# A one-block vision tower with eight experts: outputs scattered per tile, weight loads in steps, a first chunk of two tiles, routing in another order

## The chip, the cores and the metric

One NeuronCore of a Trainium2 chip runs the whole kernel in one launch. The metric is the time of one launch on the device in microseconds (us). Its engines: TensorE (PE in the rows; PEld is its weight load), VectorE (DVE), ScalarE (ACT), GpSimd (POOL) and SyncE (SP, which only issues DMAs here). Each engine runs its own list of instructions in order; semaphores tie them.

## What is computed

The input is 32 images of 64x64x3; patches of 16x16 make 512 tokens of width 192. Everything is float32.

```python
h = patchify(x) @ W + b + pos_emb                    # 512 tokens x 192
h = layernorm(h + attention(h))                      # 12 heads of 16, over the 32 images of a patch
gates = softmax(h @ Wr + br); top_g, top_i = top_k(gates, 2)
out = 0
for e in range(8):
    w_e = sum(top_g * (top_i == e), -1)
    out += w_e[:, None] * (gelu(h @ W1[e] + b1[e]) @ W2[e] + b2[e])   # 192 -> 768 -> 192
h = layernorm(h + out)
```

## The kernel before, in words

**Stages.** The patch embedding, q, k, v, the attention in three units of scores (`scores(u)`, `values(i)`, `attend(u)`) and the projection come first. Then the layernorm gives `x1`, ScalarE splits off the high part `xs_hi` for the selecting matmuls, and VectorE makes `xs_lo`, the rest (L620, L622).

**Routing.** VectorE finds the two best experts of each token (L592 to L613, `chosen`). TensorE counts by matmuls (`count_rows`, L945): `rank` is a token's place in its expert's list, `total` the length of each list; one semaphore, `counted`, tells of both. Only the chosen pairs are computed: 1024 pairs are laid into tiles of 128 rows, one tile for each of the 8 experts and 7 more for what is over (`TILES` is 15). VectorE works out whose the 7 are (`whose_no`, L678), which row of which extra tile a token has (`over_row`, L688), and the slot of every pair in the 15 x 128 slots (`slot_at`, L709, semaphore `slots_ready`).

**Gather.** Tiles are gathered by matmul in chunks of 4, 4, 4 and 3 (L57). `pick_rows(c)` (VectorE, L633) writes a 0/1 matrix for each of the four token tiles; `gather(c)` (TensorE, L966) multiplies high and low parts by it into banks 4 and 5; ScalarE copies the first 128 rows out (`copy_main`, L437), VectorE the others (`copy_tail`, L644).

**Experts.** For tile j, `up(j)` (L981) is the first layer, ScalarE's `gelu(j)` (L442) the activation, `down(j)` (L998) the second layer, and VectorE copies the result to `y_tile` (L732). TensorE's order is written out: up(0), wait for `slots_ready` (L1015), then for each j up(j+1), perhaps a gather, down(j).

**Weights.** SP asks for all inputs and for the weights of all eight experts at the start (L292 to L302), with nothing between. Later, for each tile j, it stores `y_tile` to the DRAM tensor `y_slots` (L308), and for j below 7 reads the number of an extra tile's expert and loads its weights into the slot of tile j (L310 to L318).

**End.** When all 15 stores are done (`y_stored`), POOL issues eight indirect gathers, one for each token tile and rank, that fetch each token's two expert rows into `y_back` by `slot_at` (L360 to L368). VectorE adds them with their gates to `acc` (`add_output`, L748; `acc` holds x1 and the mixed second bias), takes statistics, and the second layernorm goes out; POOL scales three of the four token tiles (L372), VectorE the last (L769).

Of the kernel before, what the change touches and what calls it, by code (L numbers as in the profile page):

```python
# [12 lines left out]
P = 128  # L13
PATCH = 16
HEADS = 12
TOP_K = 2
# [15 lines left out]
C_END = 280  # L32


def build(nc, xw, cols_in, wqk_in, wv_in, wout_in, woutd_in, w1, w2, b1, b2, out):
# [19 lines left out]
    assert EXTRA == 7  # L55
    CHUNK = 4
    CHUNKS = [range(c, min(c + CHUNK, TILES)) for c in range(0, TILES, CHUNK)]  # L57

    with ExitStack() as ctx:
# [74 lines left out]
        y_slots = nc.dram_tensor("y_slots", (TILES * P, E), F32).ap()  # L134
# [48 lines left out]
        y_stored = sem("y_stored")  # L183
        y_here = [sem(f"y_here{i}") for i in range(NT)]
# [91 lines left out]
        total = bank[7][:, NT * EXPERTS:(NT + 1) * EXPERTS]  # L276
# [13 lines left out]
        @block.sync  # L290
        def _(sp):
            for c in range(KC):  # L292
                sp.dma_start(xw_sb[:, c, :], xw[c]).then_inc(xw_in[c], 16)
            sp.dma_start(wqk[:, :, :], wqk_in).then_inc(wqk_here, 16)
            sp.dma_start(woutd[:, :, :], woutd_in).then_inc(woutd_here, 16)
            sp.dma_start(wv[:, :, :, :], wv_in).then_inc(wv_here, 16)

            sp.dma_start(wout[:, :, 0:E], wout_in).then_inc(wout_here, 16)
            for e in range(EXPERTS):
                sp.dma_start(w1_sb[e][:, :], w1[e]).then_inc(w1_in[e], 16)  # L300
                sp.dma_start(w2_sb[e][:, :, :], w2[e]).then_inc(w2_in[e], 16)
            sp.dma_start(b2_sb[:, :], b2).then_inc(b2_here, 16)  # L302


            sp.wait_ge(whose_ready, 1)
            for j in range(TILES):
                sp.wait_ge(y_tile_ready, j + 1)
                sp.dma_start(y_slots[P * j:P * (j + 1), :], y_tile[:, j, :]).then_inc(y_stored, 16)  # L308
                if j < EXTRA:
                    e = sp.value_load(whose_no[0:1, j:j + 1], min_val=0, max_val=EXPERTS - 1)  # L310
                    sp.wait_ge(down_done, j + 1)
                    sp.dma_start(w1_sb[j][:, :], w1[bass.ds(e, 1)].rearrange("o p f -> (o p) f")) \
                        .then_inc(w1_in[j], 16)
                    sp.dma_start(w2_sb[j][:, :, :],
                                 w2[bass.ds(e, 1)].rearrange("o p t f -> (o p) t f")) \
                        .then_inc(w2_in[j], 16)
                    sp.dma_start(b1_extra[:, j, :], b1[bass.ds(e, 1)].rearrange("o p t -> (o p) t")) \
                        .then_inc(b1_in[j], 16)  # L318
# [58 lines left out]
        def _(act):  # L377
# [75 lines left out]
            for j in range(TILES):  # L453
                gelu(j)
                if j % CHUNK == 2 and j + 2 < TILES:
                    copy_main(j // CHUNK + 1)
# [7 lines left out]
        def _(dve):  # L464
            nc.vector.memset(ones[:, :], 1.0).then_inc(all_ones, 1)
            nc.vector.memset(zeros[:, :, :], 0).then_inc(zeros_ready, 1)
            nc.vector.memset(extra_sum[:, 0:1], 0.0).then_inc(zeros_ready, 1)
            dve.wait_ge(all_ones, 1)
# [132 lines left out]
            for w in range(NT):  # L601
# [13 lines left out]
            nc.vector.tensor_tensor(  # L615
                lshift[:, :, :], logit[:, :, 0:EXPERTS + TOP_K],
                logit[:, :, EXPERTS:EXPERTS + 1].broadcast_to([P, NT, EXPERTS + TOP_K]),
                ALU.subtract).then_inc(shift_ready, 1)
            dve.wait_ge(xs_hi_ready, 2)
            nc.vector.tensor_tensor(xs_lo[:, :, 0:E], x1[:, :, :], xs_hi[:, :, 0:E].bitcast(F32),  # L620
                                    ALU.subtract).then_inc(xs_lo_ready, 1)
            nc.vector.tensor_tensor(xs_lo[:, :, E:2 * P], x1[:, :, EA:E],  # L622
                                    xs_hi[:, :, E:2 * P].bitcast(F32),
                                    ALU.subtract).then_inc(xs_lo_ready, 1)

# [7 lines left out]
            def pick_rows(c):  # L633
                n = len(CHUNKS[c])
                for w in range(NT):
                    rows = rank1[:, w, CHUNK * c:CHUNK * c + n] if c < 2 else \
                        over_row[:, w, CHUNK * (c - 2):CHUNK * (c - 2) + n]
# [11 lines left out]
            def by_expert(a, n):  # L649
                return a.unsqueeze(2).broadcast_to([P, EXPERTS, n])  # L650

            pick_rows(0)


            rt_step(nc.vector.tensor_tensor(
# [5 lines left out]
                op0=ALU.is_ge, op1=ALU.mult))  # L661
# [27 lines left out]
            copy_tail(0)  # L689
            pick_rows(1)  # L690


            rt_step(nc.vector.tensor_tensor(
                own_at[:, :, :], rank,
                cols[:, C_E128:C_E128 + EXPERTS].unsqueeze(1).broadcast_to([P, NT, EXPERTS]),
                ALU.add), wait=False)
# [12 lines left out]
            nc.vector.tensor_copy(slot_at[:, :], slot_no[:, :, :].rearrange("p w n -> p (w n)")) \  # L709
                .then_inc(slots_ready, 1)  # L710
# [13 lines left out]

            for j in range(TILES):
                if j % CHUNK == 1 and j + 3 < TILES:
                    c = j // CHUNK + 1
# [20 lines left out]
            def add_output(wp):  # L748
                dve.wait_ge(acc_ready, wp // 2 + 1)
                dve.wait_ge(y_here[wp], 16 * TOP_K)  # L750
# [23 lines left out]
        def _(pe):  # L774
# [170 lines left out]
            def count_rows():  # L945
# [9 lines left out]
                for w in range(1, NT):  # L955
                    pe.matmul(counts[:, EXPERTS * w:], ones_r[:, :], of(0, NT - w), start=False,
                              stop=False, skip_group_check=True)
                for w in range(NT):
                    mm = pe.matmul(total, ones_r[:, :], of(w, w + 1), start=False,
# [4 lines left out]
            warm(WARM_COPY, bank[6])  # L964

            def gather(c):  # L966
# [4 lines left out]
                for w in range(NT):  # L971
                    pe.wait_ge(pick_ready, NT * c + w + 1)
                    for xs in (xs_hi, xs_lo):
# [7 lines left out]
            def up(j):  # L981
                s = j if j < EXPERTS else j - EXPERTS
                at = slice(P * (j % CHUNK), P * (j % CHUNK + 1))
                pe.wait_ge(w1_in[s], 16 if j < EXPERTS else 32)
                pe.wait_ge(xg_ready, 2 * (j // CHUNK + 1))
                if j > 1:
                    pe.wait_ge(gelu_done, HT * (j - 1))
                xa, xb = xg_a[j // CHUNK % 2], xg_b[j // CHUNK % 2]
# [21 lines left out]
            pe.wait_ge(xs_lo_ready, 2)  # L1010
            gather(0)
            pe.wait_ge(x1_act, NT)
            pe.wait_ge(rt, 1)
            up(0)
            pe.wait_ge(slots_ready, 1)  # L1015
            for j in range(TILES):
                if j + 1 < TILES:
                    up(j + 1)
                if j % CHUNK == 1 and j + 3 < TILES:
                    gather(j // CHUNK + 1)  # L1020
# [16 lines left out]
def pack(x, tok_w, tok_b, pos, wq, bq, wk, bk, wv, bv, wout, bout, w1, b1, w2, b2, wr, br):  # L1037
# [33 lines left out]
    cols[:, C_ROW:C_ROW + P] = np.arange(1, P + 1)  # L1071
    cols[:, C_WR:C_WR + experts] = wr[0:P]
# [54 lines left out]
```

## Time and profile before

| | us |
|---|---|
| median of three runs | 157.14 |
| lowest, highest run | 153.96, 157.91 |
| the profiled execution | 153.51 |
| its span, first to last instruction | 151.7 |
| time around the span | 1.8 |
| TensorE busy in it | 124.4 (82%) |
| VectorE, ScalarE, POOL busy | 49.1, 46.4, 16.2 |
| moved by DMA | 24.06 MB |

Times in rows are us from the start of the span. A busy TensorE is not one at its peak, since matmuls are pipelined. What counts is which chain of work ended last: work that is done beside it costs nothing.

### The profile page before, as it was taken

What the parts mean: (1) busy time and instruction counts of PE and PEld (TensorE: products, weight loads), DVE (VectorE), ACT (ScalarE), POOL (GpSimd) and SP (SyncE); (2) the same over time, 40 slices, a digit from 0 to 9 for tenths busy, and PEclk for the clock granted to TensorE, in tenths of its full rate; (3) what the DMA queues carried; (4) which work ended last, traced back from release to release, by engine and by line L of the source; (5) the groups of instructions that cost most, each with busy time, mean ns of one, the idle gap of its engine ahead of it and who ended that gap; (6) DMA issues with size and microseconds to landing.
All of it is one profiled execution on the core that took longest, in us unless ns stands there. A gap on an engine that the chain in (4) does not pass through costs nothing.

```text
span 151.7 us, 3069 instructions
## 1 busy us (share of the span) xinstructions
PE 124.4 (82%) x1274; PEld 104.5 (69%) x1274; DVE 49.1 (32%) x148; ACT 46.4 (31%) x128; POOL 16.2 (11%) x24
## 2 busy tenths in 40 slices
PE   5999996767898866999999999999999999950000
PEld 5443474536897755989999989999999999930000
DVE  2003455930258998005300007000020000051653
ACT  3000135311259414441322341444314322700100
POOL 5000002220000000000000000000000000027782
PEclk9999999978999999999999999999999999996555
DMA  5999999990000000035199891794000000002222
GB/s 149 394 402 409 414 411 409 410 398 27 4 4 2 0 0 0 4 110 230 38 339 328 298 311 43 212 327 166 30 0 26 26 26 30 26 26 72 79 81 79
DMA packets 10189, 24.06 MB, mean 159 GB/s; under 512 B 2104, under 2 KB 5184, under 8 KB 10176
## 3 DMA queue, kind: packets, MB, share of 16 engines
q1 hardware_dynamic: 9648, 22.94, 41.3%
q0 software_dynamic: 384, 0.79, 1.9%
q8 instruction: 10, 0.16, 0.5%
q10 hardware_dynamic: 144, 0.14, 0.3%
q14 instruction: 3, 0.02, 0.0%
HBM read 22.00 MB, written 1.87 MB: 157 GB/s over the span
## 4 chain that ended last, share of the span: by engine, by line
PE 72%; DVE 9%; issue 7%; POOL 5%; DMA 3%; ACT 2%; POOLq 0%; DVEq 0%
PE banks L1005 21%; PE banks L990 13%; PE banks L995 8%; PE banks L975 7%; PE banks L862 5%; POOL y_back L365 5%; PE banks L786 4%; PE banks L827 4%; DVE pick L638 3%; PE banks L779 2%; PE banks L847 2%; PE banks L791 2%; PE banks L901 2%; DMA y_back<-y_slots,slot_at 2%; ACT x L427 1%
## 5 line engine op out<-in xcount | busy, mean ns | idle before, releaser
L1005 PE MATMUL banks<-w_sb,hidden 128*128 128x192 f32 x180 | 32.7, 332 | 0.0
L1005 PEld LDWEIGHTS banks<-w_sb,hidden 128*128 128x128 f32 x180 | 29.1, 190 | 1.5
L990 PE MATMUL banks<-xg_a,w_sb 128*128 128x128 f32 x180 | 22.7, 276 | 2.5 <-DVE slot_at L709 1.3
L990 PEld LDWEIGHTS banks<-xg_a,w_sb 128*128 128x128 f32 x180 | 21.9, 192 | 3.1 <-issue 1.6
L449 ACT ACTIVATE hidden<-banks,cols 128x128 f32<-128x128 f32 x48 | 13.3, 376 | 23.2 <-PE banks L995 23.2
L732 DVE COPY y_tile<-banks 128x192 f32<-128x192 f32 x15 | 5.4, 357 | 45.1 <-PE banks L1005 45.1
L365 POOL DMA_INDIRECT y_back<-y_slots,slot_at x8 | 7.8, 973 | 106.1 <-DMA y_slots<-y_tile 104.0
L449 ACT ACTIVATE hidden<-banks,b_extra 128x128 f32<-128x128 f32 x42 | 11.6, 375 | 20.0 <-PE banks L995 20.0
L995 PE MATMUL banks<-xg_b,w_sb 64*128 64x128 f32 x180 | 14.1, 289 | 0.0
L995 PEld LDWEIGHTS banks<-xg_b,w_sb 64*128 64x128 f32 x180 | 11.2, 187 | 1.8
L975 PE MATMUL banks<-pick,xs_hi 128*128 128x512 f32 (+1 forms) x32 | 10.0, 392 | 0.4 <-DVE pick L638 0.4
L862 PE MATMUL banks<-wv,hT 128*32 128x192 f32 x128 | 7.2, 361 | 3.7 <-issue 3.7
L975 PE MATMUL banks<-pick,xs_lo 128*128 128x512 f32 (+1 forms) x32 | 9.6, 380 | 0.0
L779 PE MATMUL banks<-ident 128*128 128x128 f32 x50 | 7.8, 321 | 1.5 <-POOL ident L331 1.5
L779 PEld LDWEIGHTS banks<-ident 128*128 128x128 f32 x50 | 7.3, 230 | 1.5 <-POOL ident L331 1.5
L647 DVE COPY xg_b<-banks 128x512 f32<-128x512 f32 (+1 forms) x4 | 2.6, 658 | 16.4 <-PE banks L975 16.4
L862 PEld LDWEIGHTS banks<-wv,hT 128*32 128x32 f32 x128 | 4.3, 117 | 3.9 <-issue 2.6
L975 PEld LDWEIGHTS banks<-pick,xs_hi 128*128 128x128 f32 x32 | 5.7, 188 | 1.8 <-issue 0.6
L975 PEld LDWEIGHTS banks<-pick,xs_lo 128*128 128x128 f32 x32 | 5.9, 188 | 1.1
L460 ACT ACTIVATE std<-mv,cols 128x1 f32<-128x1 f32 x4 | 1.2, 294 | 16.1 <-DVE mv L766 16.1
L786 PE MATMUL banks<-xw_sb 128*128 128x512 f32 x12 | 5.9, 617 | 0.0
L350 POOL TENSOR_TENSOR prob<-expd,row_inv 128x512 f32<-128x512 f32 x3 | 3.1, 1047 | 25.3 <-DVE row_inv L523 25.3
(140 smaller groups left out, 119.6 us busy)
## 6 DMA issues: line engine op xcount, KB each, us to landing
w_sb<-in_w_dram SPq DMA_DIRECT2D x30, 576.0 KB, 8.1
xw_sb<-in_xw_dram SPq DMA_DIRECT2D x6, 352.0 KB, 4.7
y_slots<-y_tile SPq DMA_DIRECT2D x15, 96.0 KB, 1.6
wqk<-in_wqk_dram SPq DMA_DIRECT2D x1, 384.0 KB, 6.3
wv<-in_wv_dram SPq DMA_DIRECT2D x1, 384.0 KB, 6.9
out_dram<-y_out SPq DMA_DIRECT2D x4, 96.0 KB, 1.6
woutd<-in_woutd_dram SPq DMA_DIRECT2D x1, 193.0 KB, 6.4
wout<-in_wout_dram SPq DMA_DIRECT2D x1, 192.0 KB, 7.0
```

Source lines behind the costliest of these rows:

```text
L365: nc.gpsimd.indirect_dma_start(y_back[:, i, :], None, y_slots, bass.IndirectOffsetOnAxis(ap=slot_at[:, i:i + 1], axis=0)) \
L449: nc.scalar.activation(hidden[j % 2][:, t, :], up_part(j, t), ACT.Gelu, bias=bias) \
L638: nc.vector.tensor_tensor(pick[:, w, 0:P * n].rearrange("p (j r) -> p j r", j=n), cols[:, C_ROW:C_ROW + P].unsqueeze(1).broadcast_to([P, n ...
L732: nc.vector.tensor_copy(y_tile[:, j, :], down_part(j)).then_inc(y_tile_ready, 1)
L779: pe.matmul(b[:, BANK - P:BANK], ident[:, 0:b.shape[0]], ident[:, :], start=True, stop=True)
L786: return pe.matmul(bank[0], xw_sb[:, c, TOKENS:TOKENS + EA], xw_sb[:, c, 0:TOKENS], start=(c == 0), stop=(c == KC - 1), skip_group_check=True)
L827: return pe.matmul(dst, wqk[:, kt, P * part:P * (part + 1)], hT[:, kt, :], start=(kt == 0), stop=(kt == 1), skip_group_check=True)
L862: mm = pe.matmul(b[at:at + IMGS, E * (a % 2):E * (a % 2 + 1)], hT[:, kt, tok], wv[:, kt, h, :], start=(kt == 0), stop=(kt == 1), skip_grou ...
L975: mm = pe.matmul(bank[4 + k][:, 0:n], xs[:, w, P * k:P * (k + 1)], pick[:, w, 0:n], start=(w == 0 and xs is xs_hi), stop=(w == NT - 1 and ...
L990: pe.matmul(up_part(j, t), w1_sb[s][:, P * t:P * (t + 1)], xa[:, at], start=(t < 2), stop=False, skip_group_check=True)
L995: pe.matmul(up_part(j, t), w1_sb[s][rows, tail], xb[rows, at], start=False, stop=True, skip_group_check=True).then_inc(up_done, 1)
L1005: mm = pe.matmul(down_part(j), hidden[j % 2][:, t, :], w2_sb[s][:, t, :], start=(t == 0), stop=(t == HT - 1))
```

## The change

1. **Outputs scattered per tile.** The slot of each pair is turned into a place in a table: after the slot, five VectorE steps (compare with tile bounds, sum, scale, combine, copy) make `slot_at` address `place`, a DRAM table of 128 x 16 row numbers that SP has filled with a spare row. POOL scatters each token's row number into it in eight indirect DMAs, waits for each before the next, and reads the table back (`place_here`). Then for each tile it waits for `y_tile` and for the scatter before, and writes the tile's 128 rows to their tokens' rows of `y_rows`. The stores to `y_slots` and the eight gathers at the end go; SP reads `y_rows` back with four plain loads.
2. **Weights in steps.** Experts 0 and 1 are asked for at the start, 2 and 3 when the attention is done, e = 4 to 7 when up(e-4) is done, those of extra tile k when down(k) and up(k+4) are done.
3. **Chunks** of 2, 4, 2, 4 and 3 tiles; the gather takes all high parts first and then the low ones; gather(1) stands right behind up(0), and TensorE waits for `whose_ready` before down(0) instead of for `slots_ready`.
4. **Order of routing on VectorE.** `counted` tells of the ranks first and of the totals second. The picks of chunk 0 follow the ranks at once; then come `xs_lo`, `lshift`, copy and picks of chunk 1, and only then the routing of the extra tiles, the slots and the gates.

```diff
-    CHUNKS = [range(c, min(c + CHUNK, TILES)) for c in range(0, TILES, CHUNK)]
+    CHUNKS = [range(0, 2), range(2, 6), range(6, 8), range(8, 12), range(12, 15)]
+    CHUNK_OF = [c for c, tiles in enumerate(CHUNKS) for _ in tiles]
...
-        total = bank[7][:, NT * EXPERTS:(NT + 1) * EXPERTS]
+        total = bank[6][:, 0:EXPERTS]
...
+            load(0, w1[0], w2[0])
+            load(1, w1[1], w2[1])
             sp.dma_start(b2_sb[:, :], b2).then_inc(b2_here, 16)
+            sp.wait_ge(const_ready, 2)
+            sp.dma_start(place.rearrange("(p j) o -> p (j o)", p=P), empty[:, :]) \
+                .then_inc(place_empty, 16)
+            sp.wait_ge(attn_b_done, 1)
+            load(2, w1[2], w2[2])
+            load(3, w1[3], w2[3])
+            for e in range(4, EXPERTS):
+                sp.wait_ge(up_done, HT * (e - 3))
+                load(e, w1[e], w2[e])
             sp.wait_ge(whose_ready, 1)
...
+            for k in range(EXTRA):
+                e = sp.value_load(whose_no[0:1, k:k + 1], min_val=0, max_val=EXPERTS - 1)
+                sp.wait_ge(down_done, k + 1)
+                sp.wait_ge(up_done, HT * (k + 5))
+                load(k, w1[bass.ds(e, 1)].rearrange("o p f -> (o p) f"),
+                     w2[bass.ds(e, 1)].rearrange("o p t f -> (o p) t f"))
...
+            by_token = y_rows[0:TOP_K * TOKENS, :].rearrange("(n w p) e -> w p n e", n=TOP_K, w=NT)
+            sp.wait_ge(y_stored, 16 * TILES)
+            for w in range(NT):
+                sp.dma_start(y_back[:, TOP_K * w:TOP_K * (w + 1), :], by_token[w]) \
+                    .then_inc(y_here[w], 16)
...
             pool.wait_ge(slots_ready, 1)
-            pool.wait_ge(y_stored, 16 * TILES)
-            for w in range(NT):
-                for n in range(TOP_K):
-                    i = TOP_K * w + n
-                    nc.gpsimd.indirect_dma_start(
-                        y_back[:, i, :], None, y_slots,
-                        bass.IndirectOffsetOnAxis(ap=slot_at[:, i:i + 1], axis=0)) \
-                        .then_inc(y_here[w], 16)
+            pool.wait_ge(place_empty, 16)
+            for i in range(NT * TOP_K):
+                if i:
+                    pool.wait_ge(place_done, 16 * i)
+                nc.gpsimd.indirect_dma_start(
+                    place, bass.IndirectOffsetOnAxis(ap=slot_at[:, i:i + 1], axis=0),
+                    token_row[:, i:i + 1], None).then_inc(place_done, 16)
+            pool.wait_ge(place_done, 16 * NT * TOP_K)
+            pool.dma_start(place_here[:, :], place.rearrange("(p j) o -> p (j o)", p=P)) \
+                .then_inc(place_in, 16)
+            pool.wait_ge(place_in, 16)
+            for j in range(TILES):
+                pool.wait_ge(y_tile_ready, j + 1)
+                if j:
+                    pool.wait_ge(y_stored, 16 * j)
+                nc.gpsimd.indirect_dma_start(
+                    y_rows, bass.IndirectOffsetOnAxis(ap=place_here[:, j:j + 1], axis=0),
+                    y_tile[:, j, :], None).then_inc(y_stored, 16)
...
             nc.vector.tensor_tensor(chosen[:, :, :], hot[:, :, 0, :], hot[:, :, 1, :],
                                     ALU.add).then_inc(chosen_ready, 1)
-            nc.vector.tensor_tensor(lshift...)
+            dve.wait_ge(counted, 1)
...
+            pick_rows(0)
             dve.wait_ge(xs_hi_ready, 2)
...
+            nc.vector.tensor_tensor(lshift...)
+            copy_tail(0)
+            pick_rows(1)
+            dve.wait_ge(counted, 2)
...
-            copy_tail(0)
-            pick_rows(1)
...
+            rt_step(nc.vector.tensor_tensor(
+                opened[:, :, :], slots.unsqueeze(2).broadcast_to(by_open),
+                cols[:, C_OPEN:C_OPEN + TILES - 1].unsqueeze(1).broadcast_to(by_open), ALU.is_ge))
...
+            copy_tail(1)
+            pick_rows(2)
...
             gather(0)
             pe.wait_ge(x1_act, NT)
-            pe.wait_ge(rt, 1)
+            pe.wait_ge(logits_out, 1)
             up(0)
-            pe.wait_ge(slots_ready, 1)
+            gather(1)
             for j in range(TILES):
                 if j + 1 < TILES:
                     up(j + 1)
-                if j % CHUNK == 1 and j + 3 < TILES:
-                    gather(j // CHUNK + 1)
+                if j + 3 < TILES and CHUNK_OF[j + 3] > CHUNK_OF[j + 2]:
+                    gather(CHUNK_OF[j + 3])
+                if j == 0:
+                    pe.wait_ge(whose_ready, 1)
                 down(j)
```

## Rows read from the trace of the kernel before

**Rows 1.** Stretches: us, busy by engine (instructions), granted clock, DMA share, GB/s.
```profile
core 0: us, PE busy (x) PEld busy (x) DVE busy (x) ACT busy (x) POOL busy (x), PEclk, DMA share, GB/s
20.00:25.00 5.00, 3.82 (x117) 2.42 (x110) 3.61 (x6) 3.38 (x5) 0.09 (x1) 1.00 1.03 413
30.00:35.00 5.00, 2.75 (x44) 1.55 (x47) 1.75 (x4) 0.96 (x2) 1.26 (x2) 0.72 0.85 340
65.00:133.00 68.00, 68.00 (x523) 63.17 (x522) 10.89 (x25) 24.51 (x82) 0.00 (x0) 1.00 0.43 143
```
**Rows 2.** The chain that ended last, its end: start us, us, what.
```profile
122.10 1.34 PE banks L990 x12
...
126.46 1.34 PE banks L990 x12
...
128.66 4.11 PE banks L1005 x24
...
133.18 1.59 DMA y_slots<-y_tile
...
134.82 0.80 issue
135.62 1.17 POOL y_back L365
136.78 0.30 issue
137.09 0.95 POOL y_back L365
...
144.59 2.56 DMA y_back<-y_slots,slot_at
...
147.25 0.42 DVE part L751
...
149.29 0.38 DVE y_out L769
```
**Rows 3.** The same chain, the attention, and one gather of four tiles.
```profile
23.82 1.51 issue
...
25.66 1.06 PE banks L847 x64
26.72 2.73 PE banks L862 x63
29.45 2.18 issue
31.63 2.61 PE banks L862 x33
...
37.63 0.80 issue
...
66.19 3.93 PE banks L975 x16
```
**Rows 4.** DMA from 20 to 36 us (first row) and from 62 to 106 us.
```profile
q8 instruction: 3, 0.05, 1.3%
...
w_sb<-in_w_dram SPq DMA_DIRECT2D x14, 576.0 KB, 5.3
y_slots<-y_tile SPq DMA_DIRECT2D x8, 96.0 KB, 3.8
```
**Rows 5.** Instructions in order of time: start us, us, engine, line, what [idle before, releaser].
```profile
22.73 1.44 ACT L396 ACTIVATE q_b<-banks,cols 64x512 f32<-64x512 f32 x2
...
48.16 0.96 DVE L620 TENSOR_TENSOR xs_lo<-x,xs_hi 128x768 fp32r<-128x768 f32 x1 [0.20 <-ACT xs_hi L432]
...
49.59 2.50 DVE L638 TENSOR_TENSOR pick<-cols,rank 128x512 fp32r<-128x512 f32 x4
49.69 1.28 ACT L435 ACT_TABLE_LOAD   x1
...
55.57 1.58 PE L990 MATMUL banks<-xg_a,w_sb 128*128 128x128 f32 x12 [1.18 <-DVE xg_b L647]
...
59.36 1.60 PE L990 MATMUL banks<-xg_a,w_sb 128*128 128x128 f32 x12 [1.34 <-DVE slot_at L709]
```

More of the change, by code:

```diff
@@ L634, in pick_rows @@
                 n = len(CHUNKS[c])
+                first = CHUNKS[c][0]
                 for w in range(NT):
-                    rows = rank1[:, w, CHUNK * c:CHUNK * c + n] if c < 2 else \
-                        over_row[:, w, CHUNK * (c - 2):CHUNK * (c - 2) + n]
+                    rows = rank1[:, w, first:first + n] if first < EXPERTS else \
+                        over_row[:, w, first - EXPERTS:first - EXPERTS + n]
                     nc.vector.tensor_tensor(
@@ L708, in _ @@
             rt_step(nc.vector.tensor_reduce(slot_no[:, :, :], slot_of[:, :, :, :], AX, ALU.add))
-            nc.vector.tensor_copy(slot_at[:, :], slot_no[:, :, :].rearrange("p w n -> p (w n)")) \
-                .then_inc(slots_ready, 1)
+            slots = slot_no[:, :, :].rearrange("p w n -> p (w n)")
+            by_open = [P, NT * TOP_K, TILES - 1]
+            rt_step(nc.vector.tensor_tensor(
+                opened[:, :, :], slots.unsqueeze(2).broadcast_to(by_open),
+                cols[:, C_OPEN:C_OPEN + TILES - 1].unsqueeze(1).broadcast_to(by_open), ALU.is_ge))
+            rt_step(nc.vector.tensor_reduce(tile_no[:, :], opened[:, :, :], AX, ALU.add),
+                    wait=False)
+            rt_step(nc.vector.tensor_scalar(slots, slots, float(TILES + 1), None, ALU.mult))
+            rt_step(nc.vector.scalar_tensor_tensor(
+                out=tile_no[:, :], in0=tile_no[:, :], scalar=float(1 - P * (TILES + 1)), in1=slots,
+                op0=ALU.mult, op1=ALU.add))
+            nc.vector.tensor_copy(slot_at[:, :], tile_no[:, :]).then_inc(slots_ready, 1)
             dve.wait_ge(rt_exp, 1)
@@ L955, in count_rows @@
                 for w in range(1, NT):
[L956 removed]
+                    mm = pe.matmul(counts[:, EXPERTS * w:], ones_r[:, :], of(0, NT - w), start=False,
                               stop=False, skip_group_check=True)
+                mm.then_inc(counted, 1)
                 for w in range(NT):
[L959 removed]
+                    mm = pe.matmul(total, ones_r[:, :], of(w, w + 1), start=(w == 0),
                                    stop=(w == NT - 1), skip_group_check=True)
@@ L970, in gather @@
                     pe.wait_ge(xg_ready, 2 * c)
-                for w in range(NT):
-                    pe.wait_ge(pick_ready, NT * c + w + 1)
-                    for xs in (xs_hi, xs_lo):
+                for xs in (xs_hi, xs_lo):
+                    for w in range(NT):
+                        if xs is xs_hi:
+                            pe.wait_ge(pick_ready, NT * c + w + 1)
+                        elif c == 0:
+                            pe.wait_ge(xs_lo_ready, 2)
                         for k in range(2):
@@ L1071, in pack @@
     cols[:, C_ROW:C_ROW + P] = np.arange(1, P + 1)
+    for i in range(8):
+        cols[:, C_MAP + i] = 512 * (i % 2) + P * (i // 2) + np.arange(P)
+    cols[:, C_OPEN:C_OPEN + 14] = P * np.arange(1, 15)
+    cols[:, C_MAP + 8] = 1024 + np.arange(P)
     cols[:, C_WR:C_WR + experts] = wr[0:P]
```

92 lines of the change are left out of this document (49 added, 43 removed).

## Prediction, made before the change was run

> **What bounds the kernel now.** Read the stretches first, then the chain that ended last from its end backwards, then the same chain early on, and only then single instructions. The stretches [rows 1] show two regimes. From 65 to 133 us TensorE is busy all of the 68 us: the expert stage is bound by it, and nothing that VectorE, ScalarE or the weight loads do there is on the path. From 20 to 25 and from 30 to 35 us it is busy for only 3.8 and 2.8 us although the attention is its work, and the DMA engines are full (share 1.03 and 0.85).
>
> The end [rows 2]: one expert tile costs 126.46 - 122.10 = 4.36 us of TensorE, of which 2.2 are the first layer and 2.15 the second. After the last matmul (128.66 + 4.11 = 132.77) the tile is copied, stored (1.59), and only then do eight gathers run one after another on POOL, 0.95 + 0.30 us each, the last of which lands 2.56 us after its start; the final adds and the norm of each of the four token tiles follow, and the program ends at 151.7. From the fourth first add (147.25) to the last normalised tile (149.29 + 0.38 = 149.67) are 2.4 us, about 1.5 for adds and statistics and 0.95 for root, reciprocal and scaling; the store takes 2.0 more.
>
> The front [rows 3]: TensorE stands still three times inside a run of matmuls, for 1.51, 2.18 and 0.80 us, with nothing that it waits for ("issue"). Between the first two stalls lie 1 + 64 + 63 = 128 matmul records, and between the second and the third 128 again or very nearly: a regular block. The instruction queue moved three packets between 20 and 36 us [rows 4], as many as there are stalls, beside engines full of weights. I read the stalls as TensorE waiting for its next block of instructions behind the expert weights, all 16 loads of which are asked for at once.
>
> **The change, part by part.** All sums are against the profiled execution: span 151.7, time 153.51. The three runs shown have a median of 157.14, 2.4% above it; I carry the ratio over to the median.
>
> Weights in steps. After two experts the loads stop until the attention's end. Ahead of that stand 3.3 MB of inputs and 2.3 MB of weights; at the roughly 410 GB/s of [rows 1] they are through at about 17 us, so the instruction blocks no longer queue behind 7 MB more. Of the first stall 1.4 us count (the third score unit started at 25.66, but its q_b operand was there at 22.73 + 1.44 = 24.17 [rows 5]), of the second 2.2, of the third 0.8. The 33 records behind the second stall took 2.61 us at a mean granted clock of 0.72, where 63 records took 2.73 just before: without the stall 1.4, so 1.2 more. Sum 5.6 us, all on the chain. Bounds: 0 (the stalls are of another kind) to 5.6. I take 5.6, since the row of the DMA share names a cause. The later loads are hidden: each is asked for when tile e-4 has been through its first layer, three tiles of 4.36 us ahead, and the loads of the same size in the loop landed in 5.3 us [rows 4]. If that cover failed, TensorE would wait at its first layer.
>
> The Trainium skill ("Runtime: NRT & Kernel Launch", Instruction fetch mechanics) says that instructions come in 16 KiB blocks of 256, fetched ahead, and that a boundary's cost is mostly hidden. The block agrees (128 matmuls with their 128 weight loads); the hiding does not agree with [rows 3]. By that rule the stalls would be something else and stay: a rival below.
>
> First chunk and order of routing. The picks of four tiles take 2.50 us [rows 5], of two somewhat over half, 1.4; a gather of four takes 3.93 [rows 3], of two about 2.0. Today the picks start at 49.59 and the first layer at 55.57. Changed: the ranks are taken as soon as the first count is there, ahead of the two low-part subtractions (0.96 and less than half of that, the first from 48.16), so the picks run from about 48.8 to 50.2, the subtractions end at 51.45, the low half of the gather (half of 2.0) at 52.4. What comes late next is ScalarE: the shifted logits now come after the subtractions (51.65), so the small exponential and the table load behind it (1.28 us from 49.69 today) end at 53.4, and its copy of the first chunk at 53.75. The first layer starts at 53.9: 1.7 us earlier. It is then followed by the second gather of four tiles (3.93) instead of the 1.34 us wait for the slots [rows 5], so tile 1 starts at 60.2 against 59.36; but nine instead of eleven tiles remain to be gathered, half of 3.93 less. Net 1.1 us earlier at TensorE's end: 132.77 - 1.1 - 5.6 = 126.1. The slots are late: picks of chunk 1 come first (to 55.35), then the same steps as today plus five small ones (0.2 to 0.3 us each, about 1.1): ready at 60.5 instead of 59.3, less 5.6 = 54.9. Bounds for this part: -1.9 to +1 us, as ScalarE's chain is hidden or not. The two constant copies and the 24 further columns stand beside the input loads and cost nothing.
>
> The scatters. Eight gathers and the wait for the last store go; four plain loads of 192 KB come, and 8 + 1 + 15 steps on POOL, each of which waits for the one before. No row shows an indirect store. Its step is bounded below by 2.5 (0.95 to issue, 1.27 as a store lands after its own 0.33 us issue, 0.3 gap), above by 3.6 (0.80 gap after a wait, 1.17 for the instruction, 1.65 to land, as the first gather of [rows 2]). I take 2.9, the gather's 2.56 to land plus the 0.30 gap, the nearest rows [rows 2]. Beside weight loads it takes longer: stores queued behind them landed in 3.8 in the median instead of 1.6 [rows 4]; a scatter comes at any moment of a burst and has a queue of its own, so about a quarter of these 2.2 us, 0.6: 3.5 (bounds 2.9 to 5.1). The weight loads run until about 105: the last waits for tile 10's first layer (101.4, counted back from 126.1) and needs 4 us.
>
> The chain on POOL, then: 54.9 + 0.8 + 8 x 3.5 + 3.2 (reading the table back) = 86.9, when five tiles are waiting. Five scatters by 104.4, ten more at 2.9: 133.4. That is later than TensorE allows (last tile copied at 126.5), so the POOL chain sets the end. Behind it: the first load 2.5 us (the gather's 1.6 after its own instruction, the issue of 0.33, and some 0.5 for the bytes), four token tiles at 1.55 (no longer 2.5 apart by two gathers each), 0.95 for the last norm, 2.0 for the store: 11.7. Span 145.1, 6.6 us or 4.3% less: 146.9 against 153.51, and **150.4** against the median of 157.14.
>
> The Trainium skill ("DMA: Bandwidth & Descriptors", Anatomy of one DMA) puts such a transfer at 2.0 us plus its bytes at 436 GB/s, most of it the receipt of the write, worst towards HBM; as an estimate 2.2 for a tile, and with the gap the first rival's sum. The gather here took 2.6.
>
> **Rivals.** (1) Short steps: at up to 2.75 us quiet and 3.1 loaded POOL catches up (126.9) before TensorE is done; then tiles 13 and 14, 2.1 us apart, go out from 124.4 in two steps of 2.6: 129.6 + 11.7 = 141.3, 10.4 us or 6.8% less, 146.5. For: plain stores land in 1.6. Against: the gather's 2.6.
> (2) Slower: after every wait POOL needs, where it stands to issue the next scatter, the 0.80 us and 1.17 us of the first gather, since only that one stood behind a wait. 3.64 quiet, 4.2 loaded: 55.7 + 33.6 + 4 = 93.3, three tiles by 105, twelve at 3.64: 149.4 + 11.7 = 161.1, 6.1% more, 166.8. Break-even is a quiet step of 3.2 (POOL at the tiles by 89.3, through by 139.8), 2% slower 3.35, 2% faster 3.05. Against: the first may only have been cold.
> (3) The stalls stay: everything 5.6 later, 150.7, 0.7% less, 156.1.
>
> **How the numbers follow.** Forecast 0.40, (1) 0.25, (2) 0.20, (3) 0.15. About 2% is what a measurement of this kernel can tell from no change. Faster: 0.37 of the forecast and all of (1); same: the rest of the forecast, 0.13 of (3) and 0.02 of (2); slower: 0.18 of (2) and 0.02 of (3). The range goes from a little beyond (1), 145, into (2), 161; the forecast's own, for quiet steps of 2.8 to 3.1, is 149 to 155.
>
> **What would show it.** Right: DMA share near zero from 18 us to the attention's end, no issue gaps there, and attention over about 5 us earlier; first-layer start 7 us earlier; POOL a chain of 24 steps from 55 us whose end, not TensorE's, releases the loads. Wrong: TensorE waiting for weights in the loop; issue gaps at the same records with idle DMA; steps above 3.2 us; or scatters that keep up, with the end 3 us behind the last tile.

## The result, and the profile after

| us | before | after |
|---|---|---|
| median (10 runs each) | 155.28 | 160.68 |
| lowest, highest | 153.19, 157.91 | 159.39, 161.71 |
| profiled execution, its span | 153.51, 151.7 | 160.55, 158.3 |

The ratio is 1.0453 [1.0394, 1.0512]: 4.5% slower, where 4.3% faster was forecast. It is taken against the five runs of before from 153.19 to 153.96 us; the five from 156.61 up are left out, since runs of before of that length had a lower granted clock (0.90 to 0.91 in the mean, against 0.93 to 0.95). The stages of the forecast, each against the profile after:

| us from the start of the span | forecast | after | off by |
|---|---|---|---|
| first layer of tile 0 starts | 48.3 | 48.15 | -0.1 |
| first table scatter starts | 55.7 | 55.39 | -0.3 |
| first tile scatter starts | 86.9 | 94.90 | **+8.0** |
| TensorE's last expert matmul ends | 126.1 | 125.75 | -0.35 |
| last tile scatter landed | 133.4 | 146.78 | **+13.4** |
| end of the span | 145.1 | 158.3 | +13.2 |

So what concerns TensorE came out within 0.4 us of the forecast, and all of the miss is POOL's chain. Its two parts: +8.0 until the table is back, +5.4 for the fifteen tiles.

The chain that ended last, after (start us, us, what):

```profile
29.84 0.65 issue
...
45.99 0.24 ACT lexp L478
46.25 1.28 ACT L479
...
47.74 0.27 ACT xg_a L484
...
48.15 1.58 PE banks L1058 x12
...
50.59 3.93 PE banks L1042 x16
54.52 1.34 PE banks L1058 x12
...
122.22 0.02 POOLq L409
122.24 0.71 issue
122.95 2.31 DMA y_rows<-y_tile,place_here
...
144.44 2.32 DMA y_rows<-y_tile,place_here
146.78 2.53 DMA y_back<-y_rows
...
149.41 0.43 DVE part L814
...
155.82 0.38 DVE y_out L832
```

Read it from the end. The three stalls of [rows 3] are gone. The one issue piece left in the attention, 0.65 us, is none of them: the kernel before has it too, with 0.62 us at 34.24, in front of the same matmuls. Before the first layer stands ScalarE's chain that the forecast put there: small exponential, table load (1.28), and only then the copy of the chunk. At 119.87 us the chain as printed goes over from TensorE to POOL's scatters and follows them to 146.78 (the scatters' own list, below, shows that it is POOL's chain from 55 us on); the quiet step is 2.31 to land, 0.71 issue and some 0.05 more: 3.07. TensorE has been done for 20 us by then.

The stretches, after (columns as in [rows 1]):

```profile
20.00:25.00 5.00, 4.61 (x173) 3.20 (x166) 3.40 (x6) 3.11 (x5) 0.00 (x0) 1.00 0.02 7
30.00:35.00 5.00, 4.51 (x172) 4.32 (x176) 1.36 (x3) 0.86 (x2) 0.72 (x1) 1.00 0.01 3
...
55.00:70.00 15.00, 15.00 (x130) 14.03 (x129) 3.96 (x14) 5.26 (x20) 4.09 (x4) 1.00 0.76 233
70.00:90.00 20.00, 20.00 (x150) 18.61 (x150) 6.29 (x13) 7.33 (x26) 4.58 (x5) 1.00 0.61 188
```

From 20 to 35 us the DMA share is 0.02 and 0.01, where it was 1.03 and 0.85, and TensorE is busy for 4.5 us of five. Of the loads that left there, those of experts 2 and 3 are now asked for at 35.6 us and those of experts 4 to 7 between 50.7 and 65.9. Together with the loads of the extra tiles, which start at 70 us (before: at 66), they fill 55 to 90 us (share 0.76 and 0.61), which is where the table scatters run. That is the collision. POOL's scatters, after (start us, us, instruction, in brackets the idle time before it and what ended it):

```profile
55.39 1.21 POOL L399 DMA_INDIRECT place<-token_row,slot_at  x1 [24.67 <-DVE slot_at L771]
58.06 0.96 POOL L399 DMA_INDIRECT place<-token_row,slot_at  x1 [1.46 <-DMA place<-token_row,slot_at]
63.99 0.96 POOL L399 DMA_INDIRECT place<-token_row,slot_at  x1 [4.97 <-DMA place<-token_row,slot_at]
...
89.67 0.59 POOL L403 DMA_DIRECT2D place_here<-place  x1 [1.48 <-DMA place<-token_row,slot_at]
94.90 0.99 POOL L410 DMA_INDIRECT y_rows<-y_tile,place_here  x1 [4.64 <-DMA place_here<-place]
...
115.24 0.96 POOL L410 DMA_INDIRECT y_rows<-y_tile,place_here  x1 [2.11 <-DMA y_rows<-y_tile,place_here]
119.87 0.96 POOL L410 DMA_INDIRECT y_rows<-y_tile,place_here  x1 [3.68 <-DVE y_tile L795]
```

The eight table steps take 89.67 - 55.39 = 34.28, 4.29 each (2.44 to 5.93), and reading the table back 94.90 - 89.67 = 5.23. The idle time before a scatter shows the state of the DMA engines: 1.46 where the landing was undisturbed, up to 4.97 beside loads. Two of the eight steps, the first and the last (2.67 and 2.44), met a DMA share of 0.10 and less; the six between, beside loads, took 4.86 in the mean. Of the tiles, three steps lie beside loads (4.65, 5.37, 4.18), then the step settles at 3.07. One later step is 4.63 (115.24 to 119.87); a `y_tile` is named as its releaser, but this scatter's tile had been ready since 91 us, so it was the scatter before, whose last packets came late. An instruction block moved at that time (116.7 to 118.0 us). In e5, e7, e8 and e11, below, the one long step among the quiet ones is again the one during which a block moves; in e8, where the block comes at 126 us, it is the step from 124.87 to 128.78. So the block is the likely cause; no run changes it alone.

### The profile page after: what moved, and what is told of

It is laid out like the page before. It is cut to its first block, busy times and chain, and to the rows that moved or that the text cites. A ratio compares the mean times of both kernels' runs of the same rounds, so it can differ in the third digit from the quotient of the medians.

```text
span 158.3 us, 3140 instructions
## 1 busy us (share of the span) xinstructions
PE 122.8 (78%) x1290; PEld 104.9 (66%) x1290; DVE 49.7 (31%) x159; ACT 46.3 (29%) x129; POOL 31.8 (20%) x40
## 4 chain that ended last, share of the span: by engine, by line
PE 66%; DMA 15%; DVE 8%; issue 5%; ACT 4%; POOL 0%; POOLq 0%; DVEq 0%
PE banks L1073 17%; DMA y_rows<-y_tile,place_here 13%; PE banks L1058 12%; PE banks L1042 8%; PE banks L1063 8%; PE banks L849 4%; PE banks L890 4%; PE banks L925 3%; PE banks L842 2%; PE banks L854 2%; DMA y_back<-y_rows 2%; PE banks L910 1%; PE banks L964 1%; PE banks L988 1%; DVE stats L827 1%
## 5 line engine op out<-in xcount | busy, mean ns | idle before, releaser
L410 POOL DMA_INDIRECT y_rows<-y_tile,place_here x15 | 14.4, 961 | 40.7 <-DMA y_rows<-y_tile,place_here 32.4
L399 POOL DMA_INDIRECT place<-token_row,slot_at x8 | 8.3, 1043 | 49.1 <-DVE slot_at L771 24.7
L1042 PE MATMUL banks<-pick,xs_lo 128*128 128x256 f32 (+2 forms) x40 | 7.9, 339 | 0.6 <-DVE xs_lo L695 0.6
L1042 PE MATMUL banks<-pick,xs_hi 128*128 128x256 f32 (+2 forms) x40 | 8.3, 349 | 0.0
L814 DVE SCALAR_TENSOR_TENSOR part<-y_back,gates,acc 128x192 f32<-128x192 f32 x4 | 1.6, 404 | 19.8 <-DMA y_back<-y_rows 19.8
L686 DVE COPY xg_b<-banks 128x256 f32<-128x256 f32 (+2 forms) x5 | 2.8, 556 | 15.7 <-PE banks L1042 15.7
L1042 PEld LDWEIGHTS banks<-pick,xs_lo 128*128 128x128 f32 x40 | 6.4, 188 | 1.5 <-DVE xs_lo L695 0.8
L1042 PEld LDWEIGHTS banks<-pick,xs_hi 128*128 128x128 f32 x40 | 6.2, 188 | 1.0
L849 PE MATMUL banks<-xw_sb 128*128 128x512 f32 x12 | 6.4, 659 | 0.0
```

The costliest lines, as they stand in the source:

```text
L399: nc.gpsimd.indirect_dma_start(place, bass.IndirectOffsetOnAxis(ap=slot_at[:, i:i + 1], axis=0), token_row[:, i:i + 1], None).then_inc(pla ...
L410: nc.gpsimd.indirect_dma_start(y_rows, bass.IndirectOffsetOnAxis(ap=place_here[:, j:j + 1], axis=0), y_tile[:, j, :], None).then_inc(y_sto ...
L849: return pe.matmul(bank[0], xw_sb[:, c, TOKENS:TOKENS + EA], xw_sb[:, c, 0:TOKENS], start=(c == 0), stop=(c == KC - 1), skip_group_check=True)
L1042: mm = pe.matmul(bank[4 + k][:, 0:n], xs[:, w, P * k:P * (k + 1)], pick[:, w, 0:n], start=(w == 0 and xs is xs_hi), stop=(w == NT - 1 and ...
```

## The experiments

Theory A, from the profile after: the weights in steps and the new order save 6 to 7 us, and the whole loss is POOL's chain, of which most is the landing beside weight loads, and the chain exists only because each scatter waits for the one before. Rivals: the new order or the steps lose time themselves; the scatters cost so much that they'd lose without their waits too.

**e1: the changed kernel with the old end.** The table, its constants, the five extra VectorE steps and the scatters go; the fifteen stores, the eight gathers and `slot_at` of before come back, and with the stores the place at which before asks for the extra tiles' weights.

```diff
-            for k in range(EXTRA):
+            for j in range(TILES):
+                sp.wait_ge(y_tile_ready, j + 1)
+                sp.dma_start(y_slots[P * j:P * (j + 1), :], y_tile[:, j, :]).then_inc(y_stored, 16)
...
-            for i in range(NT * TOP_K):
-                if i:
-                    pool.wait_ge(place_done, 16 * i)
...
+            pool.wait_ge(y_stored, 16 * TILES)
```

> The changed kernel with the end of before: 15 plain stores, eight gathers after the last, extra weights asked for after each store; stepped first weights, chunks and order of routing stay. My theory (the scatter chain on POOL alone costs the time, the rest gains): TensorE done at 126 us as in the changed kernel, then before's end of 18.9 us: span 145, ratio to before 0.956. Rival (stepped loads or the new order cost time that the trace does not show as theirs): span 150 or more, ratio above 0.99.

Measured: 147.16 us, ratio 0.9584 [0.9537, 0.9632], span 145.6. So the new end alone (table, scatters and reading back) turns a gain of 4.2% into a loss of 4.5%.

**e2: the kernel before with the weights in steps, and nothing else.**

```diff
-            for e in range(EXPERTS):
-                sp.dma_start(w1_sb[e][:, :], w1[e]).then_inc(w1_in[e], 16)
-                sp.dma_start(w2_sb[e][:, :, :], w2[e]).then_inc(w2_in[e], 16)
+            load(0, w1[0], w2[0])
+            load(1, w1[1], w2[1])
...
+            sp.wait_ge(attn_b_done, 1)
+            load(2, w1[2], w2[2])
+            load(3, w1[3], w2[3])
+            for e in range(4, EXPERTS):
+                sp.wait_ge(up_done, HT * (e - 3))
+                load(e, w1[e], w2[e])
```

> Before with the first weights in steps, nothing else. My theory (the stalls of 1.51, 2.18 and 0.80 us are instruction blocks queued behind weights): the three stalls are gone, everything from the attention's end on 5.6 us earlier, span 146, ratio 0.963. Rival (stalls of another kind, which vanished with the new order of the program): they stay, span 151.7, ratio 1.00.

Measured: 148.07 us, 0.9659 [0.9611, 0.9707], span 145.5, which is 6.2 below the span before; forecast were 5.6. Two stretches of its profile:

```profile
20.00:25.00 5.00, 4.61 (x171) 3.20 (x166) 3.61 (x6) 3.38 (x5) 0.21 (x1) 1.00 0.03 7
30.00:35.00 5.00, 5.00 (x217) 4.73 (x216) 1.20 (x2) 0.47 (x1) 0.14 (x1) 1.00 0.02 3
```

The same matmuls, without a byte of weights beside them, run without the stalls. That the stalls hang on the queued weights is shown by this. That it is the instruction block that waits there stays the reading, but the packets fit it closely: in the profile before, blocks of 16 KB have come in at 23.93, 30.18 and 36.91 us, and the three stalls end 1.4 to 1.5 us later, at 25.34, 31.63 and 38.42. In e2 four such blocks come in from 20 to 34 us, and only the piece of 0.65 us is there, which does not depend on the loads.

**e3: the kernel before with the chunks and the order of routing alone**, all weights at the start, the old end. Its edit is parts 3 and 4 of the change.

```diff
-    CHUNKS = [range(c, min(c + CHUNK, TILES)) for c in range(0, TILES, CHUNK)]
+    CHUNKS = [range(0, 2), range(2, 6), range(6, 8), range(8, 12), range(12, 15)]
...
             pick_rows(0)
+            dve.wait_ge(xs_hi_ready, 2)
...
+            copy_tail(0)
+            pick_rows(1)
```

> Before with the chunks of 2, 4, 2, 4, 3 and the new order of routing, all weights asked for at the start, before's end. My theory: the three stalls are there as before, first layer 1.8 us earlier, TensorE done 1.1 us earlier: span 150.6, ratio 0.993. Rival (the order is worth more than I counted, the steps less): span 148 or less, ratio below 0.98.

Measured: 151.94 us once and 156.00 to 156.53 three times, median 156.08, and no ratio. The profiled execution is one of the three; the stretches show its clock:

```profile
30.00:35.00 5.00, 2.47 (x78) 1.64 (x82) 2.04 (x4) 0.99 (x3) 1.54 (x2) 0.82 0.87 351
35.00:40.00 5.00, 5.00 (x119) 4.74 (x107) 0.48 (x1) 0.47 (x1) 0.00 (x0) 0.50 0.04 14
40.00:45.00 5.00, 5.00 (x80) 4.80 (x80) 0.48 (x1) 1.85 (x3) 0.00 (x0) 0.50 0.01 3
```

Two of the three stalls are there again (1.28 and 2.18 us), and behind them the clock is 0.50, the level of 1.2 GHz, for ten us. The third, of 0.80 us, is not there; it fits that TensorE, at half the clock, gets to the next block later. (The third issue piece of this profile, 0.62 us, is the one that e2 has without any loads.) As a measure of the order this run is inconclusive; its fastest execution lies 1.3 us below the fastest of before (153.22). The better measure is e1 against e2, which have the same loads and the same end, no stalls, and ran on the same chip: 147.16 against 148.07, 0.9 us less. Forecast were 1.1; with four runs each, 146.82 to 147.47 and 147.34 to 148.54, the sign is fairly sure and the size is not. The two profiled executions end level (spans 145.6 and 145.5), but e1's attention ran 1.4 us late from its first matmuls on; from the issue piece of 0.65 us, which both have, to the end of the last expert matmul are 95.9 us in e1 and 97.3 in e2.

**e4: no scatter waits for another.** Each place in the table belongs to one pair, so the table scatters never meet. The tile scatters do: the empty slots of all tiles point to one spare block of 128 rows. With a spare block for each tile the wait has nothing left to order. `C_EMPTY` holds the 16 blocks' row numbers, in 16 further columns.

```diff
-        y_rows = nc.dram_tensor("y_rows", ((TOP_K * NT + 1) * P, E), F32).ap()
+        y_rows = nc.dram_tensor("y_rows", ((TOP_K * NT + TILES + 1) * P, E), F32).ap()
...
-                if i:
-                    pool.wait_ge(place_done, 16 * i)
...
-                if j:
-                    pool.wait_ge(y_stored, 16 * j)
...
-    cols[:, C_MAP + 8] = 1024 + np.arange(P)
+    cols[:, C_EMPTY:C_EMPTY + 16] = 1024 + np.arange(16)[None] * P + np.arange(P)[:, None]
```

> The changed kernel, with a spare block of rows of its own for each tile, so that no two scatters write the same row, and without the wait between scatters, for the table and for the tiles. My theory (the waits make the chain; an issue alone is about 1.25 us): the table is read back by about 76 us, scatters follow their tiles, the last starts right after the last tile's copy at 126.6 and lands 2.4 later, 11.5 more: span 141, ratio 0.93. Rival (the landing beside weight loads, not the wait, is what costs, or POOL's issue is the limit): scatters still late, span 150 or more.

Measured: 142.35 us, 0.9288 [0.9229, 0.9347], span 139.6. POOL's scatters:

```profile
54.82 1.21 POOL L398 DMA_INDIRECT place<-token_row,slot_at  x1 [24.64 <-DVE slot_at L768]
56.34 0.97 POOL L398 DMA_INDIRECT place<-token_row,slot_at  x1 [0.30 <-issue]
...
69.14 0.59 POOL L402 DMA_DIRECT2D place_here<-place  x1 [4.25 <-DMA place<-token_row,slot_at]
73.20 1.20 POOL L407 DMA_INDIRECT y_rows<-y_tile,place_here  x1 [3.47 <-DMA place_here<-place]
...
125.83 0.95 POOL L407 DMA_INDIRECT y_rows<-y_tile,place_here  x1 [0.99 <-DVE y_tile L792]
```

Without waits a scatter costs POOL 0.96 + 0.30 = 1.26 us; the landings overlap. The table is back at 73.20 instead of 94.90, and the last scatter starts 0.27 behind the last copied tile (125.56). The scatters as such are good: against e1 (span 145.6) the end is 6.0 us earlier. The rival that they'd lose anyhow falls.

**e5 and e6: one of the two kinds of wait alone.** e5 takes the first of these out of the changed kernel, e6 the second, with the spare blocks of e4.

```diff
-                if i:
-                    pool.wait_ge(place_done, 16 * i)
```

```diff
-                if j:
-                    pool.wait_ge(y_stored, 16 * j)
```

> The changed kernel without the waits between the eight table scatters; the tiles' scatters still wait for one another. My theory (two chains of steps add up, each step lengthened by weight loads): the table is back at about 73 us instead of 94.9; tile steps of 4.7 us while weights load, of 3.07 afterwards, just reach TensorE: the last scatter lands at 130 to 131, span 142, ratio 0.93 to 0.94. Rival (the tiles' chain alone is the limit): span 150 or more.

> The changed kernel with spare rows of its own for each tile and no wait between the tiles' scatters; the eight table scatters still wait for one another. My theory: the table is back at 94.9 as in the changed kernel, the seven waiting tiles go out 1.26 us apart, POOL has caught up by 105, the last scatter lands at 128: span 140, ratio 0.93. Rival (a late table alone costs time): span 145 or more.

Measured: e5 145.10 us, 0.9392 [0.9326, 0.9457], span 142.5; e6 142.11 us, 0.9193 [0.9097, 0.9289], span 140.3. Either edit alone turns the loss into a gain (15.8 and 18.0 us of the span after), and both together give 18.7: the two parts of the chain aren't worth their own lengths, since behind each of them stands TensorE's end at 126. In e6 the table is as late as in the changed kernel, and it costs nothing (the span is 0.7 longer than that of e4, and e6 is 0.7 behind already in the attention):

```profile
94.92 0.99 POOL L409 DMA_INDIRECT y_rows<-y_tile,place_here  x1 [4.62 <-DMA place_here<-place]
96.22 0.96 POOL L409 DMA_INDIRECT y_rows<-y_tile,place_here  x1 [0.30 <-issue]
...
107.11 0.95 POOL L409 DMA_INDIRECT y_rows<-y_tile,place_here  x1 [1.10 <-DVE y_tile L794]
...
126.47 0.95 POOL L409 DMA_INDIRECT y_rows<-y_tile,place_here  x1 [1.00 <-DVE y_tile L794]
```

From 107.11 on the releaser is the tile's copy: POOL has caught up.

**e7: what a table step costs without loads beside it.** In the changed kernel experts 2 to 7 are all asked for when the attention is done, so that they are through before the slots are there. The loads of the extra tiles stay.

```diff
             sp.wait_ge(attn_b_done, 1)
-            load(2, w1[2], w2[2])
-            load(3, w1[3], w2[3])
-            for e in range(4, EXPERTS):
-                sp.wait_ge(up_done, HT * (e - 3))
+            for e in range(2, EXPERTS):
                 load(e, w1[e], w2[e])
```

> The changed kernel with the weights of experts 2 to 7 all asked for at the attention's end, so that they are there by about 54 us; all waits on POOL stay. My theory (a step takes 3.07 us beside no loads and 4 to 5 beside them): the first five table steps, before the extra tiles' weights start at about 70, take 2.7 to 3.1 us each, the table is back at about 90 instead of 94.9, span 154, ratio about 1.02. Rival (the table's writes are slow of themselves): steps as in the changed kernel, span 158.

Measured: 154.71 us, 1.0027 [0.9980, 1.0073], span 152.4. The stretch in which the table scatters run:

```profile
55.00:70.00 15.00, 15.00 (x132) 14.16 (x130) 4.32 (x17) 5.56 (x19) 6.01 (x6) 1.00 0.03 5
```

The DMA share is 0.03, where it was 0.76. The chain there:

```profile
58.23 0.27 issue
58.50 2.16 DMA place<-token_row,slot_at
...
60.92 2.16 DMA place<-token_row,slot_at
...
68.23 3.67 DMA place<-token_row,slot_at
```

On quiet engines the same instruction lands in 2.16 and steps in 2.43; the last three, beside the loads of the extra tiles, are slower: the first of them lands in 3.67, and the steps are 3.94, 4.09 and 4.62. The table is back at 85.10, 9.8 earlier. It was expected at 90; a quiet table step is cheaper than the quiet tile step (e11, below, tells why). That the loads make the step dear is shown by this. VectorE is no rival: in the stretch shown it is busier than in the changed kernel (4.32 us against 3.96), and the steps are short. Of the 14.8 us by which the eight steps exceeded quiet ones, 9.2 are gone; these are the price of the loads of experts 4 to 7, which part 2 of the change put there. The rest is that of the extra tiles' loads, which the kernel before has at that time too.

**e8: the changed kernel with all weights at the start,** as before.

```diff
             load(0, w1[0], w2[0])
-            load(1, w1[1], w2[1])
+            for e in range(1, EXPERTS):
+                load(e, w1[e], w2[e])
```

> The changed kernel with all eight experts' weights asked for at the start as before; scatters, chunks and order stay. My theory: the stalls in the attention are back, TensorE is done at 132 instead of 126, but POOL's chain sets the end and starts 5.6 later with fewer loads beside it: span about 159, ratio 1.05, the same as the changed kernel. Rival (stepped loads are to blame for the slower kernel): span 152 or less.

Measured: 159.85 us, 1.0330 [1.0248, 1.0413], where 1.05 was expected. In its profiled execution the granted clock was 0.50 from 35 to 45 us, behind stalls of 1.43 and 2.18 us, and the span was 161.0, so only single steps are read from it: five table steps are quiet again (2.42 to 2.66), and the table is back at 94.00, although the slots came some 9 us later than in the profile after. In this kernel the steps of the weights, worth 3.4% by e2, buy nothing: what they give TensorE they take from POOL, and POOL sets the end.

**e11: the two waits before a tile scatter in the other order.** The quiet tile step was 3.07 = 2.33 + 0.74, the quiet table step 2.43 = 2.16 + 0.27, so the gap and not the landing makes most of the difference. Before a tile scatter stand two waits. Theory: only one of them can ride on the instruction that issues the scatter, the other is an instruction of its own, and here that is the one that waits. Rival: the gap belongs to the larger scatter.

```diff
-                pool.wait_ge(y_tile_ready, j + 1)
                 if j:
                     pool.wait_ge(y_stored, 16 * j)
+                pool.wait_ge(y_tile_ready, j + 1)
```

> The changed kernel with the two waits ahead of a tile's scatter in the other order: first for the scatter before, then for the tile's copy. Nothing else differs, and both waits stay. My theory (the 0.71 us between a landing and the next tile scatter belong to a wait that stands by itself in POOL's list; a table scatter, with a single wait, starts 0.27 us after the landing): the tile step without loads beside it falls from 3.07 to 2.6 us, 15 steps give 6 us, span about 152, ratio about 1.0. Rival (the 0.71 us belong to a scatter of 768-byte rows): step 3.07, span 158, ratio 1.04.

Measured: 156.43 us, 1.0142 [1.0061, 1.0224], span 155.0. The end of the scatters, and of the chain through them:

```profile
119.94 0.96 POOL L410 DMA_INDIRECT y_rows<-y_tile,place_here  x1 [3.02 <-DMA y_rows<-y_tile,place_here]
122.53 0.96 POOL L410 DMA_INDIRECT y_rows<-y_tile,place_here  x1 [1.63 <-DMA y_rows<-y_tile,place_here]
...
140.66 0.96 POOL L410 DMA_INDIRECT y_rows<-y_tile,place_here  x1 [1.64 <-DMA y_rows<-y_tile,place_here]
```

```profile
140.39 0.27 issue
140.66 2.32 DMA y_rows<-y_tile,place_here
```

The step is 2.59 and the idle time 1.63 instead of 2.11: it is the order of the waits, not the size. Which order is the dear one is easily turned round. In both kernels the trace has the wait that is written last, on L409, as an instruction of its own. In the changed kernel that is the wait for the scatter before (`POOLq L409` at 122.22 in the chain after, with 0.71 us behind it); in e11 it is the wait for the tile, long fulfilled, and the wait that ends late, written first, stands on the scatter itself. Why the one takes 0.71 us and the other 0.27 no run shows. The span is 155.0, not the 152 expected: ten quiet steps gained 4.8 us and the straggling one 0.7; the three loaded steps took 1.1 more than after (4.12, 5.83, 5.36) and the table was 0.6 later, so the last scatter landed 3.8 earlier, at 142.99. The read back behind it took 3.08 instead of 2.53.

**e9 and e10: a version better than both.** e10 is e4 once more; e9 is e4 with the shifted logits straight behind `chosen`, so that ScalarE's exponential and its table load run beside the picks.

```diff
+            nc.vector.tensor_tensor(
+                lshift[:, :, :], logit[:, :, 0:EXPERTS + TOP_K],
+                logit[:, :, EXPERTS:EXPERTS + 1].broadcast_to([P, NT, EXPERTS + TOP_K]),
+                ALU.subtract).then_inc(shift_ready, 1)
...
             pick_rows(0)
```

> The kernel of e4_free_both with the shifted logits taken right behind the chosen experts again, as before, so that ScalarE's exponential and its table load lie beside the picks. My theory (the chunk's copy on ScalarE waits 0.5 us for that table load): the copy starts at the gather's end, the first layer 0.4 us earlier, and all of it reaches the end: span 139.2 against 139.6, 0.3% less than e10. Rival (the copy on VectorE is the later one, or the gain is lost in the loop): same span as e10.

> The kernel of e4_free_both once more, on the same chip as e9, to compare the two: ratio to before 0.93, span 139.6.

Measured on one chip: e9 141.41 us, 0.9198 [0.9172, 0.9223]; e10 142.34 us, 0.9256 [0.9221, 0.9291]. The chain into the first layer of e10:

```profile
45.11 0.87 DVE xs_lo L690
...
46.71 1.28 ACT L476
...
48.21 0.27 ACT xg_a L481
...
48.62 1.58 PE banks L1055 x12
```

and of e9:

```profile
44.88 0.87 DVE xs_lo L694
...
47.35 0.44 DVE xg_b L687
...
47.92 1.58 PE banks L1055 x12
```

ScalarE's table load has left the chain, VectorE's copy stands in its place, and the first layer starts 0.70 earlier, of which 0.23 are there already at `xs_lo`, which the edit does not make earlier; the span is 0.6 shorter, the median 0.9. Of the 1.28 us no more was to be had, since VectorE's copy comes next. e9 has the lowest median here, 8% below before; by its ratio it is level with e6 (0.9193).

## Why the prediction was wrong

**The step that failed** is a term of the sum: the price of a step on POOL beside weight loads. I put it at 3.5, the quiet 2.9 and "about a quarter" of the 2.2 us that a store loses behind queued weights [rows 4], because a scatter has a queue of its own. Measured were 4.29 for a table step, against 2.43 quiet in e7: 1.86 more in the mean of all eight, and 2.43 more for the six that ran beside loads, which is all of the 2.2 and not a quarter of it. Here a queue of its own protected hardly at all from engines that were 61 to 76% busy. The prediction's own sign of being wrong, steps above 3.2 us, came true. The reading back of the table, for which I gave 3.2 as if quiet, took 5.23. Eight steps and the reading make 6.3 + 2.0 - 0.3 (earlier start) = 8.0 us.

**The tiles' share** is the same term for the greater part. All fifteen steps stood between the table and the end, as forecast. Three loaded steps took 14.2 instead of 10.5 (+3.7), the two that were counted as loaded were quiet (-0.9), one straggled (+1.7), eight quiet ones cost 3.07 instead of 2.9 (+1.4), and behind the last stands no gap (-0.6): 5.3 of the 5.4.

**The quiet step** of a tile, 2.9 against 3.07, was nearly right by luck, since two errors cancel in part: the landing is 2.33, not the gather's 2.56 of [rows 2], and the gap 0.74, not 0.30. The second rival had its gap right (0.80 against 0.74, and e11 shows that it belongs to a wait standing by itself) and its slow first instruction wrong (0.96, not 1.17). Its loaded price of 4.2 came true, and with it its sign, but by luck too: it was 3.64 quiet and 0.6 for the loads, and a table step took 2.43 and 1.86. The weakness was to give the loaded price as a guess between 2.9 and 5.1 and then to give a break-even for the quiet step alone. With 4.3 for the loaded step and nothing else changed, the sum would have been 55.7 + 8 x 4.3 + 3.2 + 3 x 4.3 + 12 x 2.9 + 11.7 = 152.7 (three tiles fall beside loads): the whole gain gone.

The Trainium skill ("DMA: Bandwidth & Descriptors", Anatomy of one DMA) has about 2.0 us plus the bytes for one transfer on this path, as an estimate 2.2 for a tile of 96 KB. The quiet landings agree (2.16 and 2.33), and that rule carried my first rival; beside loads they were 3.2 to 5.7, which its sum doesn't hold.

**What was right.** The stalls and that they hang on the queued weights: 5.6 forecast, 6.2 in e2. The order: 1.1 forecast, 0.9 between the medians of e1 and e2 and 1.4 between their traces, with ScalarE's table load as the piece that comes late. That TensorE's end agrees to 0.35 us is a little luck: in the profile after the attention ran 0.6 us later than in e2 (the issue piece at 29.84 against 29.27), which offsets what stalls and order gave beyond the forecast. The steps of the weights hidden in the loop: TensorE is busy without a gap from 55 to 126. The tail: 11.7 forecast, 11.5 measured.

**The carrying over** to the median was wrong besides, by some 3 us. I scaled the profiled execution by 2.4% to the median shown. But e1, with the very span of the forecast (145.6 against 145.1), has a median of 147.16 and a spread of 0.7 us, where before had 153.22 to 157.38 beside it. The kernels without the stalls spread by 0.4 to 2.3 us, before, e3 and e8 by 4.2 to 4.8.

The Trainium skill ("Runtime: NRT & Kernel Launch", Instruction fetch mechanics) has it that a block boundary of the instructions is mostly hidden. If the stalls are such boundaries, as read above, that holds here only while no loads are queued: four blocks come in from 20 to 34 us in e2 without a stall of this kind, and three stalls of 0.80 to 2.18 us stand in the kernel before. e2 differs from it in nothing but the time at which weights are asked for, and is 3.4% faster.

## What to carry to other kernels

Before moving loads out of one stage, look what will run in the stage that they move into: here they went from beside the attention to beside a serial chain of DMAs, and a step of it took 4.3 us in the mean instead of 2.4. A chain in which each DMA waits for the one before costs the whole landing per link, 2.4 to 4.3 us, where independent ones cost 1.26; so ask first whether the wait orders anything, and if it orders only rows that nobody reads, give each transfer its own. Where the wait must stay and has company, the order in the code matters: with the wait that ends last written first, a step on POOL took 2.59 us instead of 3.07. Price a link beside loads from a row beside loads, and compute the break-even for that price too.

## What the runs showed of the hardware

- A scatter on POOL's queue lands in 2.16 us (128 numbers) or 2.33 (128 rows of 768 bytes) on quiet engines, and in 3.2 to 5.7 beside weight loads (profile after; quiet table scatter: e7).
- Of two waits ahead of a scatter on POOL, the one written last is an instruction of its own in the trace. With the wait that ends late there, 0.71 us lie between it and the scatter (profile after); with that wait written first, the scatter starts 0.27 us after the event (e11).
- Weights queued for the DMA engines (share 1.03) stop TensorE inside a run of matmuls that waits for nothing, for 1.51, 2.18 and 0.80 us in the kernel before, and not at all in e2, where they are asked for later; in e3 and e8 the granted clock was 0.50 (1.2 GHz) from 35 to 45 us after two such stalls, where it was 1.00 in the profile after and 0.94 from 35 to 40 in the kernel before.
